# Loading the keys' weights in two halves, and giving TensorE the identity to turn while it waits

## The chip, the cores and the metric

The kernel runs on one core of a Trainium2 chip. The metric is the device time in microseconds (us) from the start to the end of one execution; the number given for a kernel is the median of its runs.

## The reference

One transformer layer on 16 batches of 256 tokens of width 512: a layer norm, cross attention with 16 heads over a context of the same shape (squared relu scores divided by their sum, in place of a softmax), a residual, a second layer norm, and a mixture of 16 experts with four chosen for each token plus shared experts. What matters here is the start of the attention:

```python
    def _L0_xattn_ref(iQ, iK, mask, Wq, Wkv, Wo, nbias):
        ...
        rq = (iQ @ Wq.T).reshape(b, q, H, ADIM)
        kv = (iK @ Wkv.T).reshape(b, s, 2, H, ADIM)
        rk, rv = (kv[:, :, 0], kv[:, :, 1])
        scores = jnp.einsum('bqhd,bshd->bhqs', rq, rk) / sqrt(ADIM)
        ...
    x = x + _L0_xattn_ref(_layernorm(x, axis=-1), ctx_1024, mask_BxSxS2_bk0, L0_xattn_Wq, L0_xattn_Wkv, L0_xattn_Wo, L0_xattn_nbias)
    x = x + _L0_ffn_ref(_layernorm(x, axis=-1), L0_ffn_w_gate, L0_ffn_w1_e, L0_ffn_w3_e, L0_ffn_w2_e, L0_ffn_w1_s, L0_ffn_w3_s, L0_ffn_w2_s)
```

## The kernel before

Every engine has a program of its own, written out by hand, and the programs meet only in semaphores. An engine works strictly down its list, so a wait holds everything behind it.

Matrices are multiplied in two parts to keep float32 accuracy: each operand is split into a high part (ScalarE casts it, the functions named `..._high`) and the low rest (VectorE, or GpSimd for the context, subtracts the high part from the original: `..._low`). A product is then three matmuls (`split_products`, line 63), so nothing can be multiplied before both parts of both operands are there.

The attention stage handles one batch in one `body(i)`. Inside it the projections of the next batch are already computed. Ahead of the first `body` stands a **prologue**, which does for batch 0 what no body does: it loads and splits the four projection weights (`wk`, `wq`, `wv`, `wo`, each 128 partitions by 2048 floats), normalises the first tokens (`moments1`, `normalise1`), turns them (`transposes`, by TensorE with the identity `ident`), and projects:

- `k_unit(0, u)`: half u of the keys, 24 matmuls into PSUM bank 1, from `wk` and `ctx_t`. Both halves use the same bank, so the second waits until VectorE has copied out the first (`keys_out`, semaphore `k_ready`).
- `q_unit(0, u)`: the same for the queries, from `wq` and the turned tokens `xn_t`. It needs `tokens_low` on VectorE.
- `v_unit(0, t)`: the values, 12 matmuls for each half of the tokens.

The raw weights arrive in two staging buffers that lie in the space of `probs`: `staged[0]` takes `wk` and then `wv`, `staged[1]` takes `wq` and then `wo`. All loads of the prologue are issued by SyncE in one queue. `wv` is loaded when the low part of `wk` is made, `wo` when that of `wq` is made (semaphore `w_low`). The reciprocal deviation of the layer norm (`inverse_std`, two small instructions) is computed by GpSimd between `moments1` and `normalise1` of VectorE.

After the prologue TensorE starts `body(0)` with `scores(0, 0)`.

Of the kernel before, what the change touches and what calls it, by code (L numbers as in the profile page):

```python
# [34 lines left out]
P = 128  # L35
# [8 lines left out]
WEIGHT_SLOTS = 4  # L44
ROUTE_CONSTS = 9
SHARED_PARTS = 2


def at_least(engine, semaphore, value):

    if not isinstance(value, int) or value > 0:
        engine.wait_ge(semaphore, value)
# [15 lines left out]
def stage_attend(nc, T, keep, sb, sem, banks, block, shared):  # L68
# [22 lines left out]
    av = banks[:, 7, :].rearrange("p (w s) -> p w s", w=2)  # L91

    w_loaded = [sem(f"w_loaded{n}") for n in range(4)]
    consts_loaded = sem("consts_loaded")
    x_loaded, ctx_loaded, mask_loaded, res_loaded, part_loaded = (
        sem(n) for n in ("x_loaded", "ctx_loaded", "mask_loaded", "res_loaded", "part_loaded"))
# [36 lines left out]
    def pick(ap, i, *more):  # L133
        if isinstance(i, int):
            return ap[(i, *more)]
        axes = {3: "a p s -> (a p) s", 4: "a p t s -> (a p) t s"}
        ap = ap[(bass.ds(i, 1), *more)]
        return ap.rearrange(axes[len(ap.shape)])

    @block.sync  # L140
    def _(sp):
        def load(dst, src, free, count, loaded):

            at_least(sp, free, count)
            sp.dma_start(dst, src).then_inc(loaded, 16)

        def load_part(e, h, nth):
            load(part[:], pick(parts, e, h), part_low_ready, nth, part_loaded)

        def store_part(e, h, nth):  # L150
            at_least(sp, part_high_ready, nth + 1)
            sp.dma_start(pick(parts_high, e, h), part_high[:].bitcast(F32)).then_inc(part_stored, 16)
            at_least(sp, part_low_ready, nth + 1)
            sp.dma_start(pick(parts_low, e, h), part_low[:].bitcast(F32)).then_inc(part_stored, 16)

        def store(dst, src, ready, count, stored):
            at_least(sp, ready, count)
            sp.dma_start(dst, src).then_inc(stored, 16)

        def back_stores(j, i):  # L160
            store(pick(base_dram, j), x1[:], x1_ready, ST * (j + 1), base_stored)
            if i is not None:
                load(x_res[:], pick(tokens, i), x1_ready, ST * i, res_loaded)
            store(pick(xn2_dram, j), xn2[:], xn2_ready, ST * (j + 1), xn2_kept)
            store(pick(T["xn2_t"], j), xn2_t[:], xn2t_ready, ST * (j + 1), xn2t_stored)

        staged = [probs[:, n, :, :, :].rearrange("p h t s -> p (h t s)").rearrange("p (c d) -> p c d", c=C)
                  for n in range(2)]
        load(ctx_in[:], pick(T["ctx_t"], 0), ctx_low, 0, ctx_loaded)
        load(staged[0], T["wk"], w_low, 0, w_loaded[0])  # L170
        load(x_in[:], pick(tokens, 0), xn_ready, 0, x_loaded)
        load(staged[1], T["wq"], w_low, 0, w_loaded[1])
        sp.wait_ge(wg_zeroed, 1)
        sp.dma_start(wg[:, :, 0:HEADS], T["wg"]).then_inc(consts_loaded, 16)
        sp.dma_start(nbias[:], T["nbias"].rearrange("(a b) -> a b", a=1).to_broadcast([P, 1])).then_inc(consts_loaded, 16)
        load(staged[0], T["wv"], w_low, 1, w_loaded[2])
        load(staged[1], T["wo"], w_low, 2, w_loaded[3])
        load(mask[:], pick(T["mask_t"], 0), bound_ready, 0, mask_loaded)
        load(x_in[:], pick(tokens, 1), xn_ready, ST, x_loaded)
        load(ctx_in[:], pick(T["ctx_t"], 1), ctx_low, 1, ctx_loaded)  # L180
        load(x_res[:], pick(tokens, 0), x1_ready, 0, res_loaded)
        load_part(0, 0, 0)

        def body(i, back=True, ahead2=True, more=True):
            if ahead2:
                load(x_in[:], pick(tokens, i + 2), xn_ready, ST * (i + 2), x_loaded)
                load(ctx_in[:], pick(T["ctx_t"], i + 2), ctx_low, i + 2, ctx_loaded)
            store_part(i, 0, 2 * i)
            load_part(i, 1, 2 * i + 1)
            if back:  # L190
                back_stores(i - 1, i)
            else:
                at_least(sp, bound_ready, ST)
            if more:

                sp.dma_start(mask[:], pick(T["mask_t"], i + 1)).then_inc(mask_loaded, 16)
            store_part(i, 1, 2 * i + 1)
            if more:
                load_part(i + 1, 0, 2 * (i + 1))

        body(0, back=False)
        body(1)
        shared.load_raw(sp)
        with sp.Fori(2, B - 2) as i:
            body(i)
        body(B - 2, ahead2=False)

        i = B - 1
        sp.wait_ge(ctx_low, B)
        sp.wait_ge(xn2t_stored, 16)  # L210
        shared.load_tokens(sp, 0)
        store_part(i, 0, 2 * i)
        load_part(i, 1, 2 * i + 1)
        back_stores(i - 1, i)
        shared.load_tokens(sp, 1)
        store_part(i, 1, 2 * i + 1)
        back_stores(i, None)
# [68 lines left out]
    def _(pe):  # L286

        def transposes(n, t):
            at_least(pe, xn_ready, ST * n + t + 1)
            at_least(pe, v_ready, ST * (n - 1) + t + 1)  # L290
            if t == 1:
                at_least(pe, x1_ready, ST * (n - 2) + 1)
            bank = 2 - 2 * t
            for c in range(C):
                last = nc.tensor.transpose(psum[:, bank, c * P:(c + 1) * P], xn[:, t, c * P:(c + 1) * P], ident[:])
            last.then_inc(xn_turned, 1)
# [8 lines left out]
            return last  # L305

        def q_unit(n, u):
            at_least(pe, w_low, 2)
            at_least(pe, xn_low, ST * (n + 1))
            if u == 1:  # L310
                at_least(pe, xn2t_ready, ST * (n - 2) + 1)
            project(psum[:, (2, 0)[u], :], wq, xn_t, u).then_inc(q_done, 1)

        def k_unit(n, u):
            at_least(pe, w_low, 1)
            at_least(pe, ctx_low, n + 1)
            if u == 0:
                at_least(pe, k_ready, 2 * n)
                at_least(pe, x1_ready, ST * (n - 1))
            else:  # L320
                at_least(pe, k_ready, 2 * n + 1)
                at_least(pe, xn2t_ready, ST * (n - 1))
            project(psum[:, 1, :], wk, ctx_t, u).then_inc(k_done, 1)

        def v_unit(n, t):
            at_least(pe, w_low, 3)
            if t == 0:
                at_least(pe, q_ready, 2 * n + 1)
                at_least(pe, gate_ready, n - 1)
            else:  # L330
                at_least(pe, q_ready, 2 * n + 2)
            tile = slice(t * P, (t + 1) * P)
            split_products(nc, psum[:, 2 - 2 * t, :],
                           [(ctx_t[:, 0, c, tile], ctx_t[:, 1, c, tile], wv[:, 0, c, :], wv[:, 1, c, :])
                            for c in range(C)]).then_inc(v_done, 1)
# [115 lines left out]
                v_unit(n, 1)  # L451

        pe.wait_ge(ident_ready, 1)
        k_unit(0, 0)
        k_unit(0, 1)
        transposes(0, 0)
        transposes(0, 1)
        q_unit(0, 0)
        q_unit(0, 1)
        v_unit(0, 0)  # L460
# [1 line left out]
        pe.wait_ge(consts_loaded, 16 * 2)  # L462
        pe.wait_ge(consts_made, 3)
        pe.wait_ge(pick_ready, 1)
        pe.wait_ge(w_low, 4)
        body(0, back=False)
        body(1)
        with pe.Fori(2, B - 1) as i:
# [13 lines left out]
    def _(act):  # L482
        copy = nc.scalar.copy

        def context_high(n):
            at_least(act, ctx_loaded, 16 * (n + 1))
            at_least(act, v_done, ST * n)
            copy(ctx_t[:, 0, :, :], ctx_in[:]).then_inc(ctx_high, 1)
# [114 lines left out]
        def weight_high(n):  # L603
            act.wait_ge(w_loaded[n], 16)
            copy((wk, wq, wv, wo)[n][:, 0, :, :], staged[n % 2]).then_inc(w_high, 1)

        context_high(0)
        weight_high(0)
        weight_high(1)
        weight_high(2)  # L610
        tokens_high(0, 0)
        tokens_high(0, 1)
        queries_out(0, 0)
        weight_high(3)
        queries_out(0, 1)
        v_out(0, 0)
        v_out(0, 1)
        act.wait_ge(consts_loaded, 16 * 2)
        act.wait_ge(w_low, 4)
        body(0, back=False)  # L620
        body(1)
        with act.Fori(2, B - 2) as i:
# [13 lines left out]
    def _(dve):  # L636
# [107 lines left out]

        def weight_low(n):
            w = (wk, wq, wv, wo)[n]
            dve.wait_ge(w_high, n + 1)
            nc.vector.tensor_tensor(w[:, 1, :, :], staged[n % 2], w[:, 0, :, :].bitcast(F32),  # L748
                                    ALU.subtract).then_inc(w_low, 1)

        dve.wait_ge(ident_ready, 1)
        nc.vector.tensor_reduce(sum_pick[:], ident[:].rearrange("p (c e) -> p e c", c=C)[:, 0:HEADS, :], AX_X,
                                ALU.add).then_inc(pick_ready, 1)
        weight_low(0)
        moments1(0)
        normalise1(0)
        weight_low(1)
        keys_out(0, 0)
        keys_out(0, 1)
        weight_low(2)  # L760
        tokens_low(0, 0)
        tokens_low(0, 1)
        weight_low(3)
        moments1(1)
        normalise1(1)
# [963 lines left out]
```

## Time and profile before

| | |
|---|---|
| median of 3 runs | 1707.24 us (1706.79 to 1712.73) |
| the profiled execution | 1712.07 us, span 1710.3 us |
| busy share of the span | PE 95%, PE weight loads 77%, VectorE 60%, GpSimd 46%, ScalarE 40% |
| TensorE's granted clock, mean | 0.987 |
| prologue, from the start to the first `scores` | 39.0 us |

The span is the time from the first to the last instruction of the profiled execution; its time includes 1.8 us around it. In the views, PE is TensorE's matmuls and PEld its weight loads, DVE is VectorE, ACT is ScalarE, POOL is GpSimd and SP is SyncE. L63 is line 63 of the kernel; as the matmuls of all projections have that one line, they are told apart by their operands. In the tile names `probs` stands for the staging buffers as well. The column PEclk is the granted clock of TensorE as a share of its full 2.4 GHz; 0.50 is 1.2 GHz.

### The profile page before, as it was taken

How to read it: one execution, taken by the hardware profiler on the slowest of the kernel's cores; microseconds unless marked ns; L12 is line 12 of the kernel's file. 1: busy time of each engine (PE TensorE's matmuls, PEld its weight loads, DVE VectorE, ACT ScalarE, POOL GpSimd, SP SyncE). 2: the span in 40 equal slices, each digit the busy share in tenths (PEclk: the TensorE clock that was granted, in tenths of full speed). 3: DMA queues.
4: the chain of work that ended last, by engine and by line, in shares of the span. 5: the costliest groups of instructions: out<-in, count | busy, mean ns of one | idle time of the engine just before them, and what ended most of it. 6: DMA issues, size and time to landing. Idle time of an engine off the chain costs nothing.

```text
span 1710.3 us, 36217 instructions
## 1 busy us (share of the span) xinstructions
PE 1617.3 (95%) x11308; PEld 1314.5 (77%) x11309; DVE 1027.9 (60%) x1635; ACT 681.6 (40%) x1050; POOL 786.3 (46%) x752
## 2 busy tenths in 40 slices
PE   5899999999999996999999999999999999999996
PEld 5677777777777773889999977888878888878775
DVE  4677777777777777487767544444444444444443
ACT  3566666666666666311111122222222222222221
POOL 1344444444444433304861125755555555555553
PEclk9999999999999997999999999999999999999999
DMA  5365565555555554234222477977888777876664
GB/s 193 138 255 199 205 205 201 203 208 199 188 185 199 190 180 150 97 111 106 99 84 77 167 285 192 207 179 183 184 183 188 182 183 179 186 180 109 112 104 58
DMA packets 100269, 288.03 MB, mean 168 GB/s; under 512 B 14128, under 2 KB 16176, under 8 KB 99440
## 3 DMA queue, kind: packets, MB, share of 16 engines
q1 hardware_dynamic: 68176, 211.08, 35.0%
q0 software_dynamic: 32032, 76.16, 24.3%
q8 instruction: 35, 0.57, 0.1%
q14 instruction: 26, 0.21, 0.0%
HBM read 164.52 MB, written 122.68 MB: 168 GB/s over the span
## 4 chain that ended last, share of the span: by engine, by line
PE 65%; issue 11%; DVE 10%; POOL 7%; ACT 5%; DMA 2%; POOLq 0%; ACTq 0%; DVEq 0%; SPq 0%
PE banks L63 55%; PE banks L1410 3%; DVE probs L699 3%; POOL expert_part_low L247 3%; PE banks L359 2%; DMA out_rows<-result,row_of_place 2%; DVE rec L706 2%; POOL rstd L237 2%; PE banks L1433 2%; ACT probs L516 1%; ACT probs L508 1%; PE banks L344 1%; ACT expert_part_high L547 1%; POOL o_t L252 1%; POOL var_eps L234 1%
## 5 line engine op out<-in xcount | busy, mean ns | idle before, releaser
L63 PE MATMUL banks<-expert_weights,rows_t 128*128 x1716 | 464.8, 408 | 4.2 <-issue 2.0
L63 PEld LDWEIGHTS banks<-expert_weights,rows_t 128*128 128x128 f32 x1716 | 301.6, 188 | 61.4 <-issue 11.0
L1345 POOL DMA_INDIRECT out_rows<-result,row_of_place x143 | 227.8, 1593 | 181.9 <-DVE result L1538 130.4
L699 DVE TENSOR_TENSOR probs<-probs,bound 128x1024 f32<-128x1024 f32 x128 | 174.7, 1405 | 88.4 <-ACT probs L508 88.2
L63 PE MATMUL banks<-expert_weights,hidden_t 128*128 x858 | 221.7, 393 | 1.4 <-DVE hidden_t L1530 1.4
L1330 POOL DMA_INDIRECT rows<-xn_rows,token_of_place x143 | 150.7, 1054 | 130.5 <-DVE row_of_place L1290 57.0
L63 PE MATMUL banks<-shared_tokens_split,shared_w 128*128 128x256 f32 x1536 | 190.9, 285 | 1.6 <-DVE shared_tokens_split L921 1.6
L63 PEld LDWEIGHTS banks<-shared_tokens_split,shared_w 128*128 128x128 f32 x1536 | 188.1, 193 | 5.3 <-issue 2.2
L63 PEld LDWEIGHTS banks<-expert_weights,hidden_t 128*128 128x128 f32 x858 | 157.4, 188 | 42.7 <-issue 2.7
L1538 DVE TENSOR_SCALAR result<-banks,rows 128x512 f32<-128x512 f32 x143 | 107.4, 751 | 115.9 <-PE banks L63 111.7
L1486 ACT CAST rows_t<-banks 128x512 fp32r<-128x512 f32 x143 | 84.0, 587 | 197.2 <-PE banks L1410 196.9
L252 POOL TENSOR_TENSOR o_t<-o_all,o_t 128x256 fp32r<-128x256 f32 x64 | 47.7, 746 | 232.4 <-ACT o_t L542 232.4
L247 POOL TENSOR_TENSOR expert_part_low<-expert_part,expert_part_high 128x1536 fp32r<-128x1536 f32 x32 | 128.3, 4008 | 51.3 <-ACT expert_part_high L547 51.3
L1526 DVE TENSOR_TENSOR hidden<-banks,silu_g 128x256 f32<-128x256 f32 x143 | 60.7, 425 | 144.4 <-ACT silu_g L1496 144.4
L516 ACT ACTIVATE probs<-probs 128x1024 f32<-128x1024 f32 x128 | 132.5, 1065 | 28.7 <-DVE probs L699 26.4
L508 ACT ACTIVATE probs<-banks,nbias_all 128x1024 f32<-128x1024 f32 x128 | 135.8, 1113 | 14.2 <-PE banks L344 14.2
L1055 POOL TENSOR_SCALAR lane_hot<-lanes,lane_of 128x128 bf16<-128x128 f32 x128 | 93.1, 746 | 101.4 <-DVE block_of L1192 83.1
L1530 DVE TENSOR_TENSOR hidden_t<-banks,hidden_t 128x256 fp32r<-128x256 f32 x143 | 60.7, 425 | 105.7 <-ACT hidden_t L1491 105.7
L1491 ACT CAST hidden_t<-banks 128x256 fp32r<-128x256 f32 x143 | 53.4, 373 | 162.3 <-PE banks L1433 162.3
L1496 ACT ACTIVATE silu_g<-banks 128x256 f32<-128x256 f32 x143 | 55.0, 385 | 155.8 <-PE banks L63 155.8
L63 PE MATMUL banks<-ctx_t,wk 128*128 128x256 f32 x768 | 102.1, 290 | 14.0 <-DVE wk L748 11.2
L63 PEld LDWEIGHTS banks<-xn_t,wq 128*128 128x128 f32 x768 | 96.3, 196 | 23.6 <-issue 12.0
(187 smaller groups left out, 2439.3 us busy)
## 6 DMA issues: line engine op xcount, KB each, us to landing
expert_part<-in_w_experts SPq DMA_DIRECT2D x32, 768.0 KB, 6.5
weights_high<-expert_part_high SPq DMA_DIRECT2D x32, 768.0 KB, 3.3
weights_low<-expert_part_low SPq DMA_DIRECT2D x32, 768.0 KB, 4.0
expert_weights<-weights_high SPq DMA_DIRECT2D x16, 1536.0 KB, 9.8
expert_weights<-weights_low SPq DMA_DIRECT2D x16, 1536.0 KB, 14.0
ctx_in<-in_ctx_t SPq DMA_DIRECT2D x16, 512.0 KB, 4.0
x_in<-in_x SPq DMA_DIRECT2D x16, 512.0 KB, 6.1
x_res<-in_x SPq DMA_DIRECT2D x16, 512.0 KB, 7.7
```

The costliest lines, as they stand in the source:

```text
L63: instruction = nc.tensor.matmul(out, left, right, start=(first and n == 0 and k == 0), stop=(last and n == len(pairs) - 1 and k == 2))
L247: nc.gpsimd.tensor_tensor(part_low[:], part[:], part_high[:].bitcast(F32), ALU.subtract).then_inc(part_low_ready, 1)
L252: nc.gpsimd.tensor_tensor(o_t[:, 1, c, :], o_all[:, c % 2, :], o_t[:, 0, c, :].bitcast(F32), ALU.subtract).then_inc(o_low, 1)
L508: nc.scalar.activation(probs[:, c % 2, heads, :, :].rearrange("p h t s -> p (h t s)"), sc[:, heads, :].rearrange("p h s -> p (h s)"), ACT. ...
L516: nc.scalar.activation(x, x, ACT.Square).then_inc(probs_ready, 1)
L699: nc.vector.tensor_tensor(x, x, allowed, ALU.min).then_inc(masked, 1)
L1055: nc.gpsimd.tensor_scalar(lane_hot[:, n % RING, :], lanes[:], lane_of[:, n // NT, n % NT:n % NT + 1], None, ALU.is_equal).then_inc(lane_ho ...
L1330: pool.indirect_dma_start(rows[:, b % TURNS, :], None, xn2_rows, bass.IndirectOffsetOnAxis(ap=plan["token"][:, b:b + 1], axis=0), bounds_c ...
L1345: pool.indirect_dma_start(T["out"], bass.IndirectOffsetOnAxis(ap=plan["row"][:, b:b + 1], axis=0), result[:, b % 4, :], None, bounds_check ...
L1486: nc.scalar.copy(rows_t[:, s, 0, :], rows_ps[s]).then_inc(rows_high, 1)
L1526: nc.vector.tensor_tensor(hidden[:, s, :], up_ps[:, s, F:2 * F], silu_g[:, s, :], ALU.mult).then_inc(hidden_ready, 1)
L1538: nc.vector.tensor_scalar(result[:, turn % 4, :], down_ps[:, turn % 2, :], rows[:, turn, bass.ds(D + expert, 1)], None, ALU.mult).then_inc ...
```

## The change

`wk` is loaded, cast and subtracted in two halves of its columns (256 of each 512), with the load of the tokens between the two. Each half has semaphores of its own (`wk_loaded`, `wk_high`, `wk_low`), so `k_unit(0, 0)` waits for the first half alone. TensorE turns the identity 28 times ahead of its first wait for weights; the results go to PSUM bank 0 and are not used. On TensorE the turning of the first tokens moves ahead of the second keys' unit. On VectorE `keys_out(0, 0)` moves ahead of the low part of `wq`, and `tokens_low` ahead of `keys_out(0, 1)` and of the low part of `wv`; on ScalarE `tokens_high` moves ahead of the cast of `wv`. Nothing behind the prologue changes, but for the counts that are waited for.

```diff
+WARM = 28
...
+    wk_loaded = [sem(f"wk_loaded{half}") for half in range(2)]
+    wk_high, wk_low = sem("wk_high"), sem("wk_low")
...
-        load(staged[0], T["wk"], w_low, 0, w_loaded[0])
+        sp.dma_start(staged[0][:, :, 0:D // 2], T["wk"][:, :, 0:D // 2]).then_inc(wk_loaded[0], 16)
         load(x_in[:], pick(tokens, 0), xn_ready, 0, x_loaded)
+        sp.dma_start(staged[0][:, :, D // 2:D], T["wk"][:, :, D // 2:D]).then_inc(wk_loaded[1], 16)
         load(staged[1], T["wq"], w_low, 0, w_loaded[1])
...
-        load(staged[0], T["wv"], w_low, 1, w_loaded[2])
-        load(staged[1], T["wo"], w_low, 2, w_loaded[3])
+        load(staged[0], T["wv"], wk_low, 2, w_loaded[2])
+        load(staged[1], T["wo"], w_low, 1, w_loaded[3])
...
         def k_unit(n, u):
-            at_least(pe, w_low, 1)
+            at_least(pe, wk_low, u + 1)
...
         pe.wait_ge(ident_ready, 1)
+        for n in range(WARM):
+            nc.tensor.transpose(psum[:, 0, 0:P], ident[:], ident[:])
         k_unit(0, 0)
-        k_unit(0, 1)
         transposes(0, 0)
         transposes(0, 1)
+        k_unit(0, 1)
         q_unit(0, 0)
...
+        def wk_half_high(half):
+            columns = slice(half * D // 2, (half + 1) * D // 2)
+            act.wait_ge(wk_loaded[half], 16)
+            copy(wk[:, 0, :, columns], staged[0][:, :, columns]).then_inc(wk_high, 1)
+
         context_high(0)
-        weight_high(0)
+        wk_half_high(0)
+        wk_half_high(1)
         weight_high(1)
-        weight_high(2)
         tokens_high(0, 0)
         tokens_high(0, 1)
+        weight_high(2)
         queries_out(0, 0)
...
+        def wk_half_low(half):
+            columns = slice(half * D // 2, (half + 1) * D // 2)
+            dve.wait_ge(wk_high, half + 1)
+            nc.vector.tensor_tensor(wk[:, 1, :, columns], staged[0][:, :, columns], wk[:, 0, :, columns].bitcast(F32),
+                                    ALU.subtract).then_inc(wk_low, 1)
...
-        weight_low(0)
+        wk_half_low(0)
         moments1(0)
+        wk_half_low(1)
         normalise1(0)
+        keys_out(0, 0)
         weight_low(1)
-        keys_out(0, 0)
+        tokens_low(0, 0)
+        tokens_low(0, 1)
         keys_out(0, 1)
         weight_low(2)
-        tokens_low(0, 0)
-        tokens_low(0, 1)
         weight_low(3)
```

How VectorE's list reads in the prologue, first before the change. The names in brackets are the semaphores that an instruction waits for; `xn_t<-banks` is `tokens_low`, `k_t<-banks` is `keys_out`.

```order
L748 TENSOR_TENSOR wk<-probs,wk 128x2048 [waits w_high]
L639 BN_STATS stats<-x_in 128x6 [waits x_loaded]
L643 BN_AGGR mean_var<-stats 128x2 x2
L648 TENSOR_SCALAR xn<-x_in,mean_var,rstd 128x512 [waits rstd1]
L748 TENSOR_TENSOR wq<-probs,wq 128x2048 [waits w_high]
L690 COPY k_t<-banks 128x512 [waits k_done] x2
L748 TENSOR_TENSOR wv<-probs,wv 128x2048 [waits w_high]
L663 TENSOR_TENSOR xn_t<-banks,xn_t 128x4x128 [waits xn_high] x2
L748 TENSOR_TENSOR wo<-probs,wo 128x2048 [waits w_high]
```

The same stretch of VectorE's list after the change:

```order
L766 TENSOR_TENSOR wk<-probs,wk 128x4x256 [waits wk_high]
L651 BN_STATS stats<-x_in 128x6 [waits x_loaded]
L655 BN_AGGR mean_var<-stats 128x2 x2
L766 TENSOR_TENSOR wk<-probs,wk 128x4x256 [waits wk_high]
L660 TENSOR_SCALAR xn<-x_in,mean_var,rstd 128x512 [waits rstd1]
L702 COPY k_t<-banks 128x512 [waits k_done]
L760 TENSOR_TENSOR wq<-probs,wq 128x2048 [waits w_high]
L675 TENSOR_TENSOR xn_t<-banks,xn_t 128x4x128 [waits xn_high] x2
L702 COPY k_t<-banks 128x512 [waits k_done]
L760 TENSOR_TENSOR wv<-probs,wv 128x2048 [waits w_high]
L760 TENSOR_TENSOR wo<-probs,wo 128x2048 [waits w_high]
```

The second half of `wk` now stands between the moments and the normalising, one copy of the keys stands ahead of `wq`, and the tokens' low part stands directly behind `wq`.

TensorE's list at the start, before the change; `banks<-ident,xn` is the turning of the tokens:

```order
L63 MATMUL banks<-ctx_t,wk 128x256 [waits ctx_low,w_low,ident_ready]
L63 MATMUL banks<-ctx_t,wk 128x256 x23
L63 MATMUL banks<-ctx_t,wk 128x256 [waits k_ready,ctx_low,w_low]
L295 MATMUL banks<-ident,xn 128x128 [waits xn_ready]
L63 MATMUL banks<-xn_t,wq 128x256 [waits xn_low,w_low]
```

And after it:

```order
L459 MATMUL banks<-ident 128x128 [waits ident_ready]
L459 MATMUL banks<-ident 128x128 x27
L64 MATMUL banks<-ctx_t,wk 128x256 [waits ctx_low,wk_low]
L299 MATMUL banks<-ident,xn 128x128 [waits xn_ready]
L64 MATMUL banks<-ctx_t,wk 128x256 [waits k_ready,ctx_low,wk_low]
L64 MATMUL banks<-xn_t,wq 128x256 [waits xn_low,w_low]
```

The 28 turns of the identity stand ahead of the first keys' unit, and the second keys' unit stands behind the turning of the tokens.

## Rows read from the trace of the kernel before

**Rows 1.** Timeline of TensorE in the prologue: start, length in us, instruction, [idle before].

```profile
11.17 5.46 PE L63 MATMUL banks<-ctx_t,wk 128*128 128x256 f32 x24 [11.17 <-DVE wk L748]
17.61 3.11 PE L63 MATMUL banks<-ctx_t,wk 128*128 128x256 f32 x24 [0.98 <-DVE k_t L690]
20.56 1.04 PE L295 MATMUL banks<-ident,xn 128*128 128x128 f32 x8
25.00 8.61 PE L63 MATMUL banks<-xn_t,wq 128*128 128x256 f32 x48 [3.40 <-DVE xn_t L663]
33.44 5.63 PE L63 MATMUL banks<-wv,ctx_t 128*128 128x512 f32 x24
39.00 1.15 PE L344 MATMUL banks<-q_t,k_t 32*128 32x256 f32 x16
```

**Rows 2.** Timeline of the other engines in the prologue.

```profile
4.30 1.04 ACT L488 CAST ctx_t<-ctx_in 128x1024 fp32r<-128x1024 f32 x1 [2.21 <-DMA ctx_in<-in_ctx_t]
5.50 2.34 POOL L241 TENSOR_TENSOR ctx_t<-ctx_in,ctx_t 128x1024 fp32r<-128x1024 f32 x1 [3.88 <-ACT ctx_t L488]
6.84 1.90 ACT L605 CAST wk<-probs 128x2048 fp32r<-128x2048 f32 x1 [1.50 <-DMA probs<-in_wk]
8.78 2.29 DVE L748 TENSOR_TENSOR wk<-probs,wk 128x2048 fp32r<-128x2048 f32 x1 [6.87 <-ACT wk L605]
10.94 1.90 ACT L605 CAST wq<-probs 128x2048 fp32r<-128x2048 f32 x1 [2.19 <-DMA probs<-in_wq]
...
12.40 0.15 DVE L643 BATCH_NORM_AGGREGATE mean_var<-stats 128x2 f32<-128x6 f32 x1
12.63 0.19 POOL L234 TENSOR_TENSOR var_eps<-mean_var,eps 128x2 f32<-128x2 f32 x1 [4.79 <-DVE mean_var L643]
...
13.66 1.00 DVE L648 TENSOR_SCALAR xn<-x_in,mean_var,rstd 128x512 f32<-128x512 f32 x2 [1.11 <-POOL rstd L237]
14.58 2.29 DVE L748 TENSOR_TENSOR wq<-probs,wq 128x2048 fp32r<-128x2048 f32 x1
...
16.78 0.69 DVE L690 COPY k_t<-banks 128x512 f32<-128x512 f32 x1
...
20.76 0.69 DVE L690 COPY k_t<-banks 128x512 f32<-128x512 f32 x1 [3.29 <-PE banks L63]
...
21.37 2.28 DVE L748 TENSOR_TENSOR wv<-probs,wv 128x2048 fp32r<-128x2048 f32 x1
23.57 1.28 DVE L663 TENSOR_TENSOR xn_t<-banks,xn_t 128x512 fp32r<-128x512 f32 x2
```

**Rows 3.** TensorE's granted clock in two stretches: after the engines' busy times PEclk.

```profile
25.00:26.00 1.00, 1.00 (x5) 1.00 (x6) 0.00 (x0) 0.00 (x0) 0.00 (x0) 0.50 1.08 432
...
31.00:32.00 1.00, 1.00 (x10) 1.00 (x10) 0.00 (x0) 1.00 (x2) 0.00 (x0) 1.00 0.00 0
```

**Rows 4.** DMA issue of `wv`, alone in the queue: KB, us from issue to landing.

```profile
probs<-in_wv SPq DMA_DIRECT2D x1, 1024.0 KB, 4.7
```

**Rows 5.** Where VectorE and GpSimd both subtract or compare: timeline, and line 699.

```profile
46.70 3.50 POOL L247 TENSOR_TENSOR expert_part_low<-expert_part,expert_part_high 128x1536 fp32r<-128x1536 f32 x1 [0.60 <-ACT expert_part_high L547]
...
48.23 4.19 DVE L699 TENSOR_TENSOR probs<-probs,bound 128x1024 f32<-128x1024 f32 x2 [0.39 <-ACT probs L508]
...
92.23 1.18 POOL L234 TENSOR_TENSOR var_eps<-mean_var,eps 128x2 f32<-128x2 f32 x1
...
L699 DVE TENSOR_TENSOR probs<-probs,bound x128: 1210/1220/3492, 41.5 to 682.0; 128x1024 f32<-128x1024 f32 x128
```

**Rows 6.** Four transposes at the lower clock, and that stretch's clock.

```profile
664.37 1.12 PE L392 MATMUL banks<-ident,xn 128*128 128x128 f32 x4 [7.78 <-DVE xn L648]
...
660.00:665.00 5.00, 0.64 (x3) 0.64 (x4) 5.00 (x2) 0.11 (x1) 5.00 (x2) 0.50 0.95 334
```

**Rows 7.** Timeline of TensorE in the first body: the same sixteen matmuls twice.

```profile
63.87 1.07 PE L359 MATMUL banks<-probs,v_nat 128*32 128x256 f32 x16
...
71.91 1.94 PE L359 MATMUL banks<-probs,v_nat 128*32 128x256 f32 x16 [3.03 <-DVE o_all L709]
```

More of the change, by code:

```diff
@@ L307, in q_unit @@
         def q_unit(n, u):
-            at_least(pe, w_low, 2)
+            at_least(pe, w_low, 1)
             at_least(pe, xn_low, ST * (n + 1))
@@ L325, in v_unit @@
         def v_unit(n, t):
-            at_least(pe, w_low, 3)
+            at_least(pe, w_low, 2)
             if t == 0:
@@ L464, in _ @@
         pe.wait_ge(pick_ready, 1)
-        pe.wait_ge(w_low, 4)
+        pe.wait_ge(w_low, 3)
         body(0, back=False)
@@ L618, in _ @@
         act.wait_ge(consts_loaded, 16 * 2)
-        act.wait_ge(w_low, 4)
+        act.wait_ge(w_low, 3)
         body(0, back=False)
@@ L746, in weight_low @@
             w = (wk, wq, wv, wo)[n]
-            dve.wait_ge(w_high, n + 1)
+            dve.wait_ge(w_high, n)
             nc.vector.tensor_tensor(w[:, 1, :, :], staged[n % 2], w[:, 0, :, :].bitcast(F32),
                                     ALU.subtract).then_inc(w_low, 1)
+        def wk_half_low(half):
[3 more added lines that the diff above has]
+                                    ALU.subtract).then_inc(wk_low, 1)
         dve.wait_ge(ident_ready, 1)
```

## The prediction

> **What bounds the kernel now.** The table of busy shares comes first: PE is busy 95% of the span, so time can only be won where PE stands still or runs at its lower clock. The slices of the page show such a place at the very start, so the timeline of PE in the prologue is next [rows 1]. There PE starts at 11.17, has a hole of 3.40 us before the queries' unit at 25.00, and reaches the first `scores` at 39.00. From there on it is nearly dense, and every load that the first body needs has landed. So the end moves with the first `scores`, and I ask what sets that moment. The same rows name the releasers: first VectorE's low part of `wk`, then its low part of the tokens. The other engines' timeline [rows 2] shows why the tokens are late. VectorE has `wq` done at 16.86, but then copies the keys' first half, waits 3.29 for the second, copies it, splits `wv` (2.28), and only at 23.57 comes to the tokens, which had been normalised at 14.66.
>
> The clock is read last. The keys' first unit takes 5.46 us and the second, the same 24 matmuls, 3.11; one ran at 1.2 GHz, the other at 2.4. The queries' 48 matmuls start after the idle 3.40 us with a granted 0.50 and get 1.00 only about 6 us later [rows 1, 3]: 8.44 us from 25.00 to 33.44.
>
> **The chain after the change, step by step** (us of the profiled execution).
>
> *Context and first half of `wk`.* The context's cast ends at 5.34 and GpSimd's low part at 7.84 [rows 2]; nothing of this changes. The loads land one behind the other: the context at 4.30, `wk` at 6.84, as their casts show, so 1 MB takes 2.5 us. The first half of `wk` lands between 5.3 and 6.9. Its cast is 1.04 (same shape as the context's). VectorE could begin at 6.4 to 7.9. But its subtraction reads two tiles of SBUF while GpSimd subtracts too. What happens then is in [rows 5]: two masks that take 1.21 each alone took 4.19 when they met GpSimd's subtraction, whose end was 46.70 + 3.50 = 50.20; less the second mask, the first ended at 51.2, one microsecond after GpSimd. So I let the half end 1.1 (half of 2.20) after 7.84: 8.95. `k_unit(0, 0)` starts at 9.05, against 11.17. If the two did not hinder each other it would be 7.9 to 8.2.
>
> *Moments, second half, normalising.* From the end of `wk` to the end of the moments were 12.55 - 11.07 = 1.48 [rows 2]: now 10.4. The tokens, now ahead of the second half, have landed by 8.2 (6.84 and half a MB more), in time. Next on VectorE is the second half of `wk` (landed about 8.6, cast about 9.7): 10.4 to 11.55. GpSimd's `var_eps` wants to start at 10.5, and is hindered in turn: the row at 92.23 shows it at 1.18 beside a mask, against 0.19 alone [rows 2, 5]. It ends at about 11.6, and from its end to the normalising were 13.66 - 12.82 = 0.84: normalising starts at 12.45, only 1.2 earlier than before. The half that was put there costs some 1.1 on this path.
>
> *Keys out, `wq`, tokens.* Normalising to the next instruction is 0.92: `keys_out(0, 0)` at 13.37. It needs the unit of 9.05, which ends at 12.2 at full clock, so it does not wait. One copy takes 0.61, so `wq` starts at 13.98 (before: 14.58). Its cast ended at 12.84 before; the pieces of `wk` are half as long now, for which I add 0.4: 13.25, still in time. `wq` takes 2.20, and the tokens' low part starts at 16.18 instead of 23.57. Their high part is on ScalarE by about 14.9. From the tokens' start to the queries' were 25.00 - 23.57 = 1.43: the queries start at 17.6. PE meanwhile turns the tokens (1.04, to 14.1) and does `k_unit(0, 1)` from 14.2 to 17.3, just in time. **Won so far: 25.00 - 17.6 = 7.4**; of this 6.8 is what stood between `wq` and the tokens (23.57 - 16.78), and 0.6 the earlier `wq`.
>
> *The queries at full clock.* PE now stands still for at most 1.0 us ahead of any of these units. `k_unit(0, 1)` to the next instruction is 20.56 - 17.61 = 2.95, twice that 5.9, against 8.44. **Won: 2.5.** The values' unit starts at 23.5; 5.56 later (39.00 - 33.44) is `scores(0, 0)`: 29.1.
>
> *What rides beside it.* `wv` is now issued at 11.6 instead of 11.1, and lands 4.7 later at 16.3 [rows 4]; cast to 18.2, low part 18.3 to 20.6, needed at 23.5. `wo` is issued at 16.2, its low part ends about 25.7, needed at 29.1: 3.4 of room against 3.8 before. The next tokens, the mask and the first expert part are behind it in the queue and come about half a microsecond earlier than before, while they are needed 9.9 earlier. The body casts the part after the first scores' relus, so I give this no price, but it is one of the things that could take back a part (below).
>
> *The 28 turns.* The identity is ready at 1.6. At the lower clock four transposes took 1.12 [rows 6], at most 0.28 each, so 28 end between 7.6 and 9.5; at the full clock eight took 1.04 [rows 1], which gives the lower bound of 0.11 each or 4.7 in all. They cost nothing up to 9.05, and up to 0.45 beyond it is covered by VectorE, which comes to the copy at 13.37.
>
> **Sum: 7.4 + 2.5 = 9.9 us less.** The profiled execution would go from 1712.07 to 1702.2. It is itself 4.8 above the median of the runs, so I take the difference to the median: 1707.24 - 9.9 = 1697.3, or -0.58%. That is close to what a measurement of this kernel can tell from no change, about 0.5%, which is 8.5 us.
>
> **The clock and the turns.** The rows have the clock rise after a stretch of matmuls, as between the two keys' units; no row has a stretch of transposes alone, and four at a time do not decide it [rows 1, 6]. So the first keys' unit may run at 5.46 again. Then it ends at 14.5, the copy starts at 14.66 instead of 13.37, and all behind it is 1.3 later: a gain of 8.6. The Trainium skill, TensorE: Matmul & The Clock Gate, section "Part 4: PE-mode transpose", says that transposes do not count as a busy engine in the way matmuls do, and that the full clock does not set in for them; by that rule the sum would be 8.6, by a clock that rises with any work 9.9. No row of this trace shows which it is.
>
> **Rivals.**
> - *The turns do not raise the clock* (above): 1698.6. For it: no row against it. It costs little, since VectorE's list is nearly as late. Its effect hangs also on the gap of a microsecond or two between the last turn and 9.05.
> - *The subtractions do not hinder each other here*: VectorE gets to `wq` when its cast is done, 13.3 at the earliest, and the queries start at 16.9: 10.6 won, 1696.6. Against it stand [rows 5].
> - *The small pieces of `wk` are slow.* `wq` is behind them in the queue. There is 0.7 of room at 13.98; if the two halves together took twice the time of `wk` (2.5 more), `wq` would be 1.7 late: 8.2 won, 1699.0.
> - *Part is given back in the first body.* At 71.91 PE had been idle for 3.03 and then ran sixteen matmuls in 1.94 instead of 1.07 [rows 7]. Where such falls come may differ between executions, and the runs of before lie 5.9 us apart. Two more such falls, each over two groups of sixteen (0.87 each), take back 3.5 and leave 6.4: 1700.8. A late load of the first body would look the same in the time.
> - *Slower: the turns outlast the wait.* PE works down its list, so the keys cannot start before the 28th. They take away the whole gain only from 9.05 + 9.9 = 19 us on, that is at 0.62 each, over twice the 0.28 of [rows 6]. At 0.9 each they would end at 26.8: 7 slower, 1714.
>
> **How the numbers follow.** Forecast 0.48, turns without effect on the clock 0.22, no hindrance 0.07, slow pieces 0.05, given back 0.15, slower 0.03. The range of 1694.5 to 1702.0 holds the first five with their scatter of some 2 us. Faster by over 0.5% (below 1698.7): most of the forecast (0.40), the no-hindrance case and a little under half of the second, 0.57. Slower 0.03; the rest, 0.40, is within 0.5%.
>
> **What would show it.** `k_unit(0, 0)` at 9.05 with 3.1 us of length (5.4 if the turns do not help); the first half of `wk` on VectorE stretched until about 8.95, and `var_eps` stretched to over 1 us; normalising at 12.45; queries at 17.6 in 5.9 us with a granted clock of 1.00; `scores(0, 0)` at 29.1; and the distance from there to the end as before. I am wrong if the loads shift the casts by more than their room, if the clock falls between the turns and the queries, or if the bodies give the time back.

## The result, and the profile after

The changed kernel takes 1700.83 us (median of 6 runs, 1698.17 to 1702.48), the kernel before 1709.55 (6 runs, 1706.79 to 1712.73). The ratio is 0.9947 with a 95% interval of 0.9932 to 0.9962: 0.5% faster, 6.5 to 11.6 us. Three more runs of before stand behind this than behind the table ahead, and its median moved from 1707.24 to 1709.55 with them. The forecast was 1697.3 us, worked out from the lower of the two: 1700.83 is 3.5 above it.

The profiled execution went from a span of 1710.3 us to one of 1700.8. First TensorE in the prologue, the timeline of the changed kernel (start, length, instruction, [idle before]), beside [rows 1]:

```profile
1.67 6.20 PE L459 MATMUL banks<-ident 128*128 128x128 f32 x28 [1.67 <-POOL ident L231]
9.09 3.13 PE L64 MATMUL banks<-ctx_t,wk 128*128 128x256 f32 x24 [1.21 <-DVE wk L766]
13.12 1.12 PE L299 MATMUL banks<-ident,xn 128*128 128x128 f32 x8 [0.91 <-DVE xn L660]
14.27 3.10 PE L64 MATMUL banks<-ctx_t,wk 128*128 128x256 f32 x24
17.66 5.99 PE L64 MATMUL banks<-xn_t,wq 128*128 128x256 f32 x48 [0.30 <-DVE xn_t L675]
23.49 5.63 PE L64 MATMUL banks<-wv,ctx_t 128*128 128x512 f32 x24
29.05 1.15 PE L348 MATMUL banks<-q_t,k_t 32*128 32x256 f32 x16
```

The hole of 3.40 us ahead of the queries is 0.30 now, the queries take 5.8 us instead of 8.4 to the next unit, and `scores(0, 0)` starts at 29.05 instead of 39.00. Both keys' units take 3.1 us.

The other engines in the same execution, beside [rows 2]:

```profile
5.97 1.05 ACT L616 CAST wk<-probs 128x1024 fp32r<-128x1024 f32 x1 [0.53 <-DMA probs<-in_wk]
...
5.59 2.35 POOL L245 TENSOR_TENSOR ctx_t<-ctx_in,ctx_t 128x1024 fp32r<-128x1024 f32 x1 [3.98 <-ACT ctx_t L494]
...
7.04 1.99 DVE L766 TENSOR_TENSOR wk<-probs,wk 128x1024 fp32r<-128x1024 f32 x1 [5.13 <-ACT wk L616]
...
10.43 1.19 DVE L766 TENSOR_TENSOR wk<-probs,wk 128x1024 fp32r<-128x1024 f32 x1
10.59 1.08 POOL L238 TENSOR_TENSOR var_eps<-mean_var,eps 128x2 f32<-128x2 f32 x1 [2.65 <-DVE mean_var L655]
...
11.82 1.90 ACT L611 CAST wq<-probs 128x2048 fp32r<-128x2048 f32 x1 [1.51 <-DMA probs<-in_wq]
12.52 1.00 DVE L660 TENSOR_SCALAR xn<-x_in,mean_var,rstd 128x512 f32<-128x512 f32 x2 [0.90 <-POOL rstd L241]
...
13.44 0.68 DVE L702 COPY k_t<-banks 128x512 f32<-128x512 f32 x1
...
14.04 2.28 DVE L760 TENSOR_TENSOR wq<-probs,wq 128x2048 fp32r<-128x2048 f32 x1
```

Two instructions of one shape stand here, the subtractions of the two halves of `wk`: 1.99 us beside GpSimd's subtraction, whose end at 7.94 the first one outlasts by 1.1, and 1.19 us where GpSimd has only two numbers for each partition to add; and that addition takes 1.08 instead of 0.19. VectorE and GpSimd hold each other up both ways.

Late in the attention the shift is the same: the four transposes of [rows 6], at 664.37 before, are now at 654.43, 9.94 earlier:

```profile
654.43 1.12 PE L396 MATMUL banks<-ident,xn 128*128 128x128 f32 x4 [7.78 <-DVE xn L660]
```

The last instruction of VectorE, before and then after, is at

```profile
1698.50 0.75 DVE L1538 TENSOR_SCALAR result<-banks,rows 128x512 f32<-128x512 f32 x1 [1.96 <-PE banks L63]
```

```profile
1688.93 0.75 DVE L1557 TENSOR_SCALAR result<-banks,rows 128x512 f32<-128x512 f32 x1 [1.96 <-PE banks L64]
```

which is 9.57 earlier. So in this execution the bodies gave nothing back, and the expert stage 0.4 us.

### The profile page after: what moved, and what is told of

The parts are those of the page before. It is cut to its first block, busy times and chain, and to the rows that moved or that the text cites. A ratio compares the mean times of both kernels' runs of the same rounds, so it can differ in the third digit from the quotient of the medians.

```text
span 1700.8 us, 36276 instructions
## 1 busy us (share of the span) xinstructions
PE 1617.5 (95%) x11336; PEld 1315.4 (77%) x11337; DVE 1028.4 (60%) x1636; ACT 681.2 (40%) x1051; POOL 788.5 (46%) x752
## 4 chain that ended last, share of the span: by engine, by line
PE 65%; issue 11%; DVE 8%; POOL 7%; ACT 5%; DMA 2%; POOLq 0%; ACTq 0%; DVEq 0%; SPq 0%
PE banks L64 56%; PE banks L1429 3%; POOL expert_part_low L251 3%; DVE probs L711 3%; DVE rec L718 2%; PE banks L363 2%; POOL rstd L241 2%; PE banks L1452 2%; DMA out_rows<-result,row_of_place 2%; ACT probs L522 1%; ACT probs L514 1%; POOL o_t L256 1%; PE banks L348 1%; ACT expert_part_high L553 1%; POOL var_eps L238 1%
## 5 line engine op out<-in xcount | busy, mean ns | idle before, releaser
L718 DVE RECIPROCAL rec<-den 128x256 f32<-128x256 f32 x64 | 112.2, 1753 | 2.2
L64 PEld LDWEIGHTS banks<-xn_t,wq 128*128 128x128 f32 x768 | 93.7, 191 | 20.4 <-DVE xn_t L675 11.6
```

Of the source, the lines that this page charges most:

```text
L64: instruction = nc.tensor.matmul(out, left, right, start=(first and n == 0 and k == 0), stop=(last and n == len(pairs) - 1 and k == 2))
L718: nc.vector.reciprocal(rec[:], den[:]).then_inc(rec_ready, 1)
```

## The experiments

A total scatters by some 4 us from run to run, more than most shares in question here, so the measure in each profile is the start of `scores(0, 0)`.

**e1: without the turns.**

```diff
-WARM = 28
+WARM = 0
```

> The changed kernel without the 28 turns of the identity. My theory (the turns bring TensorE's clock up before the first keys' unit): the first keys' unit takes 5.4 us again instead of 3.13, VectorE's copy of it starts at 14.7 instead of 13.44, and scores(0, 0) at 30.3 instead of 29.05. Rival (the clock was up for another reason, the turns do nothing): the unit stays at 3.1 and scores(0, 0) at 29.05.

TensorE's first units, in the timeline of e1:

```profile
10.05 5.44 PE L64 MATMUL banks<-ctx_t,wk 128*128 128x256 f32 x24 [10.05 <-DVE wk L766]
16.36 3.11 PE L64 MATMUL banks<-ctx_t,wk 128*128 128x256 f32 x24
```

The first unit takes 5.44 us again, so it is the turns that bring the full clock. The length shows it, and the column PEclk does not: until a profile's first recorded fall it reads 1.00 at either level. Two stretches of the kernel before, the first inside the slow keys' unit and the second inside the quick one, have 1.00 alike, with 6 and with 10 matmuls in a microsecond:

```profile
12.00:13.00 1.00, 1.00 (x6) 1.00 (x6) 0.51 (x4) 0.84 (x1) 0.29 (x2) 1.00 0.68 147
...
18.00:19.00 1.00, 1.00 (x10) 1.00 (x10) 0.00 (x0) 0.00 (x0) 0.00 (x0) 1.00 0.65 164
```

VectorE began to normalise at 13.41 and would have copied the keys 0.92 later, at 14.33; it copied them at 15.52, so the slow unit costs 1.2 us on the path. `scores(0, 0)` came at 31.13, 0.8 later than expected, since the first half of `wk` was there later: its cast began at 7.64 instead of 5.97. Nothing in the edit explains that; e5 takes it up. Even so, the new order and the halves without the turns have `scores(0, 0)` 7.87 us sooner than before.

**e2: the turns alone, in the kernel before** (the same two lines ahead of its `k_unit(0, 0)`).

> The kernel before with only the 28 turns added. My theory (the time came from VectorE's order, and the turns only help where the keys' copy waits for the unit): TensorE is idle for 3.3 us between the last turn at 7.9 and the first keys' unit at 11.17, and whatever clock that unit gets, VectorE is at wq until 16.8, so scores(0, 0) stays within 0.3 us of 39.0. Rival (the warm clock is the gain): the first unit ends 2.3 us sooner and scores(0, 0) comes 2 us sooner or more.

The first unit starts at 11.25, after 4.20 us of idle, and takes 5.34: the clock that the turns had raised was gone (0.50 in the stretch from 10 to 11 us). VectorE's copy stayed at 16.91. `scores(0, 0)` came at 37.99, a microsecond sooner and so outside my 0.3, not by the first unit but by the queries, which took 7.47 us instead of 8.61: in this execution the clock fell inside them and not ahead of them. Neither theory had that, and it is not the turns' doing as far as this one profile shows: the first unit and VectorE's copy came no sooner.

**e3: the new order alone**, the keys' weights in one load, one cast, one subtraction, and 42 turns.

```diff
-WARM = 28
+WARM = 42
...
-        sp.dma_start(staged[0][:, :, 0:D // 2], T["wk"][:, :, 0:D // 2]).then_inc(wk_loaded[0], 16)
+        sp.dma_start(staged[0], T["wk"]).then_inc(wk_loaded[0], 16)
...
-        sp.dma_start(staged[0][:, :, D // 2:D], T["wk"][:, :, D // 2:D]).then_inc(wk_loaded[1], 16)
```

(with `columns = slice(0, D)`, and the calls for the second half left out.)

> The new order on all engines, but the keys' weights in one load, one cast and one subtraction; 42 turns instead of 28, so that TensorE's idle time before its first unit at 11.2 stays under 2 us. My theory (the order carries the gain, the halves about 1.2 us of it): the subtraction of the keys' weights 8.8 to 11.1, normalising at 13.7, keys copied at 14.6, queries at 18.8, scores(0, 0) at 30.3. Rival (the halves carry it): queries at 20 us or later.

```profile
11.18 3.12 PE L64 MATMUL banks<-ctx_t,wk 128*128 128x256 f32 x24 [2.37 <-DVE wk L764]
...
18.87 5.98 PE L64 MATMUL banks<-xn_t,wq 128*128 128x256 f32 x48 [0.30 <-DVE xn_t L673]
...
30.25 1.15 PE L347 MATMUL banks<-q_t,k_t 32*128 32x256 f32 x16
```

As expected: 8.75 of the 9.95 us that `scores(0, 0)` moved come from the order with the full clock, 1.2 at best from the halves. What the order would bring without the turns was not run. An estimate from rows: the unit of 11.18 would take 5.44 as in e1 and VectorE would copy the keys at 16.8, as before the change, and not at 14.64 as here; so some 2.1 of the 8.75 are the turns' and some 6.6 the order's.

**e4: the halves and turns with the old order** on TensorE, ScalarE and VectorE.

```diff
         k_unit(0, 0)
+        k_unit(0, 1)
         transposes(0, 0)
         transposes(0, 1)
-        k_unit(0, 1)
...
         weight_high(1)
+        weight_high(2)
         tokens_high(0, 0)
         tokens_high(0, 1)
-        weight_high(2)
...
         normalise1(0)
-        keys_out(0, 0)
         weight_low(1)
-        tokens_low(0, 0)
-        tokens_low(0, 1)
+        keys_out(0, 0)
         keys_out(0, 1)
         weight_low(2)
+        tokens_low(0, 0)
+        tokens_low(0, 1)
```

> The halves of the keys' weights and the 28 turns, but with the order of before on TensorE, ScalarE and VectorE. My theory: VectorE comes to wq at 13.4, copies the keys' first half at 15.6, waits for the second unit until 19.4, and reaches the tokens at 22.3; queries at 23.7, after 3.3 us idle and so at the lower clock (8.4 us); scores(0, 0) at 37.7, a gain of 1.3 us. Rival (the halves carry the gain): scores(0, 0) at 31 us or sooner.

```profile
10.01 4.62 PE L64 MATMUL banks<-ctx_t,wk 128*128 128x256 f32 x24 [2.52 <-DVE wk L766]
18.00 5.46 PE L64 MATMUL banks<-ctx_t,wk 128*128 128x256 f32 x24 [3.36 <-DVE k_t L702]
27.73 7.36 PE L64 MATMUL banks<-xn_t,wq 128*128 128x256 f32 x48 [3.07 <-DVE xn_t L675]
...
40.48 1.15 PE L348 MATMUL banks<-q_t,k_t 32*128 32x256 f32 x16
```

Not a gain of 1.3 but a loss of 1.5 against 39.00. The earlier first unit only lengthens the idle time ahead of the second (3.36), which then runs at 1.2 GHz too and takes 2.35 us more than before. VectorE came to `wq` at 14.96 (14.58 before), because the loads landed late here too: the cast of the half began at 7.66, that of `wq` at 13.02. Against these 2.7 us stand 1.2 that the queries won, as the full clock came sooner in them. The rival fails by far; my number misses by 2.8, since I had the second unit at full clock. It is one profile.

**e5: the changed kernel once more.**

> The changed kernel once more. In its first profile the cast of the first half of the keys' weights began at 5.97 us, in the profiles of e1 and e4, which load them the same way, at 7.65, and the first keys' unit at 10.0 instead of 9.09. My theory (the loads in pieces of 1 KB have a slower and a quicker course, and the difference of 1.7 us comes and goes between executions of one kernel): this profile shows either, and the runs scatter by over 2 us. Rival (the later landing belongs to what e1 and e4 change): 5.97 again, and scores(0, 0) at 29.05.

The cast of the first half began at 6.87, between the two values I knew, so it varies within one kernel, in more than two steps. Timed, the kernel is at 1701.05 against 1711.58 (ratio 0.9939, 0.9923 to 0.9956). The timeline shows a second thing:

```profile
1.68 5.07 PE L459 MATMUL banks<-ident 128*128 128x128 f32 x28 [1.68 <-POOL ident L231]
9.23 4.44 PE L64 MATMUL banks<-ctx_t,wk 128*128 128x256 f32 x24 [2.48 <-DVE wk L766]
```

and so do two of its stretches, where the seventh value, PEclk, is the granted clock:

```profile
7.00:8.00 1.00, 0.00 (x0) 0.00 (x0) 0.05 (x1) 0.92 (x1) 0.87 (x1) 1.00 1.05 372
9.00:10.00 1.00, 0.77 (x3) 0.77 (x4) 1.00 (x3) 0.00 (x0) 0.00 (x0) 0.50 1.00 421
```

The turns took 5.07 us here instead of 6.20, so a part of them ran at the full clock already; then TensorE was idle for 2.48 us, and the keys' unit began at 1.2 GHz. Of the two stretches only the 0.50 tells the clock; for the 1.00 ahead of it the shorter turns do. VectorE's subtraction of the half began at 7.95, behind the end of GpSimd's at 7.87, and took 1.23: the hindrance of the first profile was not there. `scores(0, 0)` came at 29.55.

**e6: each half of `wk` in one piece of 4 KB for each partition.**

```diff
+        staged_half = [staged[0].rearrange("p c d -> p (c d)")[:, half * 2 * D:(half + 1) * 2 * D] for half in range(2)]
-        sp.dma_start(staged[0][:, :, 0:D // 2], T["wk"][:, :, 0:D // 2]).then_inc(wk_loaded[0], 16)
+        sp.dma_start(staged_half[0], T["wk"][:, 0, :]).then_inc(wk_loaded[0], 16)
...
-        "wk": by_chunk(wkv[:D]),
+        "wk": np.ascontiguousarray(by_chunk(wkv[:D]).reshape(P, D // P, 2, D // 2).swapaxes(1, 2)).reshape(P, 2, -1),
```

(The second half is loaded alike, and the cast and the subtraction read each half from its new place.)

> The changed kernel, with the keys' weights laid out in memory so that each half is 4 KB in one piece for each partition, instead of four pieces of 1 KB; nothing else changes. My theory (the small pieces delay the loads): the cast of wq starts at 11.0 instead of 11.82 (e1, e4: 13.05), the first half's cast at 5.6 to 6.0; scores(0, 0) stays at 29.05, as VectorE comes to wq only at 14.04. Rival (two loads more in the queue are the delay, whatever their pieces): wq's cast at 11.8 or later.

My theory of the small pieces falls: the cast of `wq` began at 12.09, no sooner than with pieces of 1 KB, and the first half's at 6.94; `scores(0, 0)` came at 29.30. In the stretch from 4 to 6 us the loads moved only 221 GB/s (last value):

```profile
4.00:6.00 2.00, 2.00 (x17) 2.00 (x16) 0.00 (x0) 1.05 (x1) 0.65 (x1) 1.00 0.93 221
```

**e7: as e6, and the context's low part by VectorE.**

```diff
-        context_low(0)
...
+        dve.wait_ge(ctx_high, 1)
+        nc.vector.tensor_tensor(ctx_t[:, 1, :, :], ctx_in[:], ctx_t[:, 0, :, :].bitcast(F32),
+                                ALU.subtract).then_inc(ctx_low, 1)
         wk_half_low(0)
```

> As e6, and the context's low part of batch 0 is subtracted by VectorE instead of GpSimd, ahead of the keys' weights. My theory (VectorE's first subtraction is held until GpSimd's ends): it takes 1.2 us instead of 1.99, the first keys' unit starts at 8.0 to 8.3 instead of 9.09, VectorE reaches wq at about 13.3 instead of 14.04, and scores(0, 0) comes at 28.3. Rival (the 1.99 us are the price of the strided half): it stays at 2.0, the unit at 9.1 or later, scores(0, 0) at 29 to 29.8.

The subtraction of the half took 1.23 us. But that does not settle the 1.99 of the first profile: the same subtraction took 1.22 or 1.23 also in e5 and e6, where GpSimd did subtract but had ended just before. It did not start the unit sooner (9.15), since the half's cast began at 6.80 and so VectorE's part at 7.87, when GpSimd would have been nearly done anyway. `scores(0, 0)` at 29.45 is no gain, and 1700.46 us (0.9934, 0.9918 to 0.9951) is not to be told from the others. My numbers for the unit and the scores missed, because I had taken the landing of one profile for a constant.

**e8: e3 once more, timed.**

> The kernel of e3 (new order, the keys' weights whole, 42 turns) with timed runs. My theory: scores(0, 0) at 30.25 in each profile, 1.2 us behind the changed kernel's best, and a median equal to the changed kernel's within 0.1%, since its loads in large pieces have only the quick course. Rival (the halves are worth their 1.2 us in every execution): the median is 1.2 us or more above the changed kernel's.

`scores(0, 0)` at 30.22, as in e3. The four runs lie between 1699.35 and 1706.1, median 1702.57 (0.9956, 0.9940 to 0.9973): 1.5 us above e5, with intervals that overlap widely. Both theories allow that, so it is undecided.

**e9: 42 turns in the changed kernel** (`WARM = 42`).

> The changed kernel with 42 turns of the identity instead of 28. With 28, the profiles show the first keys' unit at 3.13, 4.44 and 4.63 us: the turns end between 6.5 and 7.9, and where TensorE then stands idle for 2 us or more, the granted clock falls to 0.50 before or inside the unit. My theory (the idle time behind the turns decides): with 42 the turns end at 7.9 to 9.4, the unit takes 3.1 to 3.2 us, and scores(0, 0) comes at 29.1 to 30.0 as the loads land. Rival (the turns' own effect fades): the unit takes over 4 us again.

```profile
1.68 6.87 PE L459 MATMUL banks<-ident 128*128 128x128 f32 x42 [1.68 <-POOL ident L231]
9.04 3.14 PE L64 MATMUL banks<-ctx_t,wk 128*128 128x256 f32 x24 [0.49 <-DVE wk L766]
```

With 0.49 us of idle time ahead of it the unit takes 3.14 us, as my theory has it; but that an idle time of 2 us or more loses the clock, as the expectation says, was refuted already by e6, with 3.12 us behind 2.83 of idle time. `scores(0, 0)` still came at 29.48, as `wq` held it: its cast began at 12.53 and VectorE started at 14.46 after 0.64 of waiting.

**e10: one load of `wk`, cast and subtraction in halves, 42 turns.**

```diff
-        sp.dma_start(staged[0][:, :, 0:D // 2], T["wk"][:, :, 0:D // 2]).then_inc(wk_loaded[0], 16)
+        sp.dma_start(staged[0], T["wk"]).then_inc(wk_loaded[0], 16)
...
-        sp.dma_start(staged[0][:, :, D // 2:D], T["wk"][:, :, D // 2:D]).then_inc(wk_loaded[1], 16)
...
-            act.wait_ge(wk_loaded[half], 16)
+            act.wait_ge(wk_loaded[0], 16)
```

> As e9, but the keys' weights come in one load again, ahead of the tokens; cast and subtraction stay in two halves. My theory (the split load brings nothing, as its first half lands at 5.9 to 7.6 us and the whole at 6.9, and it delays wq): first cast at 6.9, first subtraction at 7.9 to 9.1, unit at 9.2, wq's cast at 10.9 instead of 11.8 to 13.1, scores(0, 0) at 29.1 to 29.3 in every profile, and a median equal to the changed kernel's or up to 1 us lower. Rival (the split load is worth what it was made for): scores(0, 0) half a microsecond or more behind e9, and a higher median.

```profile
6.91 1.99 ACT L615 CAST wk<-probs 128x1024 fp32r<-128x1024 f32 x2 [1.59 <-DMA probs<-in_wk]
10.84 1.91 ACT L610 CAST wq<-probs 128x2048 fp32r<-128x2048 f32 x1 [1.93 <-DMA probs<-in_wq]
```

The stretch from 4 to 6 us of e10, to be held against that of e6:

```profile
4.00:6.00 2.00, 2.00 (x12) 2.00 (x11) 0.00 (x0) 1.05 (x1) 0.53 (x1) 1.00 0.99 410
```

Every number came out: both casts, the unit at 9.27, `scores(0, 0)` at 29.23. The loads keep 410 GB/s where e6 had 221. Splitting the load brought nothing that splitting the work on it does not bring.

**e11: the changed kernel a third time, beside e9 and e10.**

> The changed kernel once more, beside e9 and e10 on the same chip. Expected: first half cast between 5.9 and 7.7, first keys' unit at 9.1 to 10.1 with 3.1 or 4.4 to 5.4 us, scores(0, 0) between 29.05 and 31; from there to the end as in the kernel before, 1671.3 us, within 1 us. Rival (the scatter of the time comes from the prologue): the distance from scores(0, 0) to the end is the same in all profiles to 0.3 us.

The half's cast began at 7.90, that of `wq` at 13.13. The keys' unit started at 10.26 and took 4.64, and `scores(0, 0)` came at 30.55. The cast and the unit's start are outside what I expected (up to 7.7 and 10.1). VectorE's subtraction of the half, here a microsecond behind the end of GpSimd's at 7.90, is the same instruction that took 1.99 in the first profile:

```profile
8.98 1.22 DVE L766 TENSOR_TENSOR wk<-probs,wk 128x1024 fp32r<-128x1024 f32 x1 [7.07 <-ACT wk L616]
```

Medians of the three, measured side by side: e9 1700.60 (ratio 0.9939, 0.9927 to 0.9951), e10 1701.25 and e11 1701.38 (both 0.9947, 0.9934 to 0.9960). The three are one time by this measurement. From `scores(0, 0)` to the end of the span there are 1669.1 us here, against 1671.3 before: outside my microsecond, and the rival's 0.3 is refuted as well. Over the thirteen profiles this rest lies between 1667.4 (e8) and 1672.8 (e1).

## Why the prediction was right, and where it was off

- **What bounds the start**: shown. VectorE's list order held the tokens: with the new order and the turns but without the halves (e3) `scores(0, 0)` moves by 8.75, with the halves and the turns but the old order (e4) it does not gain, and with the order and the halves but no turns (e1) it moves by 7.87. The order without either was not run.
- **First half, moments, second half**: the first profile has 8.96 for the moments' start, 10.43 for the second half and 12.52 for normalising, where I had 8.95, 10.4 and 12.45. Both hindrances of VectorE and GpSimd were there (1.99 and 1.08). That the first is due to GpSimd's instruction is shown by the same kernel in e5 and e11, where it takes 1.23 and 1.22 once GpSimd has ended; in e5 the addition took 0.20 as well. But the first step holds only if the half lands by about 6 us, and that is the term that was mis-sized. The prediction's 7.9 to 8.2 for a start of the unit without hindrance does not follow from its own latest landing: 6.9, a cast of 1.04 and a subtraction of 1.2 give 9.2 with or without it, and e7 has 9.15, e10 9.27.
- **The loads**: I gave the split 0.4 us on `wq`. Measured are 0.9 in the first profile, 1.6 in e5 and 2.2 in e11 (cast of `wq` at 11.82, 12.58 and 13.13 against 10.94). "Still in time" held in the first profile; in e9 VectorE waited 0.64 us for it. The first half I let land at up to 6.9; its cast began at 5.97, 6.87 and 7.90. And I laid the delay to the size of the pieces, which e6 refutes. The "small pieces" rival was near in size and wrong in cause.
- **The turns**: 6.20 us, ending at 7.87, within the 7.6 to 9.5. In e5 they ended at 6.75, outside it, as the range took all of them at the lower clock. Its 7.6 is not worked out, and eight transposes in 1.04 us are 0.13 each and not 0.11. That they raise the clock is shown by e1 against the first profile, and by e5, where they themselves get faster. The rule of the Trainium skill, TensorE: Matmul & The Clock Gate, section "Part 4: PE-mode transpose", that the full clock does not set in for transposes, does not hold in these runs, and the measurement decides. My second case (5.46 us for the unit) came in a part after all, for another reason: in e5 and e11 the unit takes 4.44 and 4.64, as the clock falls in the 2.48 us of idle time behind the turns (e5), or within half a microsecond of the unit's start, behind 2.65 us of it (e11). With 42 turns it does not (e9).
- **Queries and values**: 5.83 against 5.9; `scores(0, 0)` at 29.05 against 29.1. That the first of the profiles met this to 0.05 us is luck in part, as the next ones of the same kernel, at 29.55 and 30.55, show.
- **Given back later**: not in the bodies of the first profile (9.94 at the 654th microsecond). The fall in the first body that the rival names came in e11, with a granted clock of 0.50 from 35 to 41 us, and yet the rest was 2.2 us shorter than before. The runs differ in the rest, but both ways.
- **The size**: 9.9 was forecast, 8.7 is the difference of the medians, and the interval of 6.5 to 11.6 holds both. I had worked out the best course of the loads: the three profiles of the changed kernel have `scores(0, 0)` at 29.05, 29.55 and 30.55, on average 9.3 before the 39.00 of the one profile of before. The remaining half microsecond is within the scatter of the rest. The forecast time of 1697.3 is 3.5 too low: 2.3 of this are the median of before, which was 1709.55 and not 1707.24 with more runs, and 1.2 the smaller gain.

What stays open: why a queue with two half loads moves less from 4 to 6 us, whatever their pieces, and why the first half's landing differs so much between executions of one kernel.

## What to carry to other kernels

Look for the list that comes late to the one thing that is waited for, and move that thing up; here that was most of the gain, and making only the first unit early, in the old order, lost time (e4). Split the work on a tile where the consumer needs half of it, but leave the load whole until a trace shows that its half lands sooner. Work that only keeps TensorE's clock up should end close to the real work: here idle times of up to 1.21 us behind it never lost the clock, while among those of 2.02 to 2.83 us some did. And a landing time read from one profile is a sample, not a constant.

## What the runs showed of the hardware

- Transposes raise the granted clock: the keys' unit behind them took 3.13 us in the first profile and 5.44 without them (e1), and 28 of them took 6.20 us at the most and 4.79 at the least (e6), according to when it rose. Idle times of 0.49 to 2.37 us behind them left the keys' unit at 3.1 us in e9, the first profile, e8 and e3, and 2.48 to 2.65 us went with a fall before or in it (e5, e4, e11), as did 4.20 us (e2). But e6 kept the clock over 2.83 us and e7 lost it over 2.02, so the length alone does not decide.
- In the eight profiles with two half loads the cast of the first half, half a MB, began at 5.97 to 7.90 us; in the five with one load that of the whole MB began at 6.84 to 6.97. The first half was there sooner than the whole in three of the eight (the first profile, e7 and e9).
- A subtraction of two SBUF tiles on VectorE took 1.99 us beside GpSimd's and 1.19 to 1.26 without; an addition of two numbers for each partition on GpSimd took 1.08 us beside VectorE's subtraction and 0.19 without.
